# Local attention layers: inverse lengths as exp(-0.5 ln) on ScalarE in place of a square root and a reciprocal

## The edit

The square root and the reciprocal become a logarithm and an exponential, both on ScalarE, from a table set that also holds the exponential of the softmax; that set is loaded by hand at three places. The lower bound is applied by VectorE to the squared length (1e-24) ahead of the logarithm. The three inversions of the layer norms go the same way. GpSimd's code is unchanged.

```diff
+LEAST_SQUARE = 1e-24
+LOG_AND_EXP = "natural_log_exp_and_others"
...
-                def roots(t):
-                    reach(act, l, summed, 2 * t + 2)
-                    nc.scalar.activation(root[:, t % 2], length[:, t % 2], ACT.Sqrt).then_inc(rooted, 1)
+                def invert(t):
+                    reach(act, l, guarded, t + 1)
+                    nc.scalar.activation(root[:, t % 2], length[:, t % 2], ACT.Ln).then_inc(logged, 1)
+                    reach(act, l, logged, t + 1)
+                    nc.scalar.activation(inverse[:, t % 2], root[:, t % 2], ACT.Exp, scale=-0.5).then_inc(inverted, 1)
...
-                def norm_roots(g):
+                def norm_invert(g):
                     reach(act, l, norm_evened, g + 1)
-                    nc.scalar.activation(norm_root[:, cells(g)], norm_total[:, cells(g)], ACT.Sqrt).then_inc(norm_rooted, 1)
+                    nc.scalar.activation(norm_root[:, cells(g)], norm_total[:, cells(g)], ACT.Ln).then_inc(norm_logged, 1)
+                    reach(act, l, norm_logged, g + 1)
+                    nc.scalar.activation(norm_root[:, cells(g)], norm_root[:, cells(g)], ACT.Exp, scale=-0.5).then_inc(norm_inverted, 1)
...
+                nc.scalar.preload_act_table_set(LOG_AND_EXP)
                 for l in range(LAYERS):
-                    steps((square_next_q, 0), (square_k, 0), (out_q, 1), (out_k, 1), (out_p, 2), (last(first_roots), 2), (roots, 0),
+                    steps((square_next_q, 0), (square_k, 0), (out_q, 1), (out_k, 1), (out_p, 2), (last(first_invert), 2), (invert, 0),
                           (out_v, 0), (raise_p, 1), (last(lambda: square_of(0)), 1), (out_o, 2), (shift_low, 4))
                     square_of(2)
-                    norm_roots(1)
+                    norm_invert(1)
...
                         if u == NCH - LATE + 1:
-                            norm_roots(2)
+                            nc.scalar.preload_act_table_set(LOG_AND_EXP)
+                            norm_invert(2)
...
                     if l + 1 < LAYERS:
+                        nc.scalar.preload_act_table_set(LOG_AND_EXP)
                         l += 1
                         square_q(0)
...
-                def invert(t):
-                    reach(dve, l, rooted, t + 1)
-                    nc.vector.tensor_scalar(root[:, t % 2], root[:, t % 2], 1e-12, None, ALU.max).then_inc(guarded, 1)
-                    reach(dve, l, guarded, t + 1)
-                    nc.vector.reciprocal(inverse[:, t % 2], root[:, t % 2]).then_inc(inverted, 1)
+                def guard(t):
+                    reach(dve, l, summed, 2 * t + 2)
+                    nc.vector.tensor_scalar(length[:, t % 2], length[:, t % 2], LEAST_SQUARE, None, ALU.max).then_inc(guarded, 1)
...
                 for l in range(LAYERS):
-                    steps((rotate_q, 0), (lengths, 0), (rotate_k, 0), (maxima, 1), (shift, 1), (last(first_centre), 1),
-                          (invert, 0), (add, 3), (totals, 1), (even, 1), (last(second_centre), 1), (last(third_centre), 2))
-                    norm_invert(1)
+                    steps((rotate_q, 0), (lengths, 0), (guard, 0), (rotate_k, 0), (maxima, 1), (shift, 1), (last(first_centre), 1),
+                          (add, 3), (totals, 1), (even, 1), (last(second_centre), 1), (last(third_centre), 2))
```

More of the change, by code:

```diff
@@ L1298, in layers @@
         p_turned, weighed, projected = st.sem("p_turned"), st.sem("weighed"), st.sem("projected")
-        q_squared, k_squared, rooted = st.sem("q_squared"), st.sem("k_squared"), st.sem("rooted")
+        q_squared, k_squared, logged = st.sem("q_squared"), st.sem("k_squared"), st.sem("logged")
         q_out, k_out, raised = st.sem("q_out"), st.sem("k_out"), st.sem("raised")
@@ L1319, in layers @@
         lows, ups, turned, summed_up, centres = (st.sem(n) for n in ("lows", "ups", "turned", "summed_up", "centres"))
-        squared, spread, norm_evened, norm_rooted, norm_inverted = (st.sem(n) for n in ("squared", "spread", "norm_evened", "norm_rooted", "norm_inverted"))
+        squared, spread, norm_evened, norm_logged, norm_inverted = (st.sem(n) for n in ("squared", "spread", "norm_evened", "norm_logged", "norm_inverted"))
         norm_scaled, backs, outs = (st.sem(n) for n in ("norm_scaled", "backs", "outs"))
@@ L1340, in layers @@
                 (k_turned, NT), (scored, NT), (p_turned, NT), (weighed, NT), (projected, NT), (q_squared, NT), (k_squared, NT),
-                (rooted, NT), (q_out, NT), (k_out, NT), (raised, NT), (p_out, NT), (o_out, NT), (v_out, NT), (q_parts, 2 * NT),
+                (logged, NT), (q_out, NT), (k_out, NT), (raised, NT), (p_out, NT), (o_out, NT), (v_out, NT), (q_parts, 2 * NT),
                 (k_parts, 2 * NT), (summed, 2 * NT), (guarded, NT), (inverted, NT), (topped, NT), (shifted, NT), (totalled, NT),
@@ L1344, in layers @@
                 (lows, 2 * NCH), (ups, 2 * NCH), (turned, NCH), (summed_up, NCH), (centres, NCH), (squared, NCH), (spread, NCH),
-                (norm_evened, 3), (norm_rooted, 3), (norm_inverted, 3), (norm_scaled, NCH), (backs, NCH), (outs, NCH),
+                (norm_evened, 3), (norm_logged, 3), (norm_inverted, 3), (norm_scaled, NCH), (backs, NCH), (outs, NCH),
                 (lefts, len(units)), (gates, len(units)), (gelus, len(units)), (gated, len(units)), (net_summed, len(units)),
@@ L1657, in shift_low, with first_invert @@
                         low(t // 4, False)
-                def first_roots():
+                def first_invert():
                     square_of(1)
-                    norm_roots(0)
+                    norm_invert(0)
                 def square_next_q(t):
@@ L1783, in norm_even @@
                                             ALU.add).then_inc(norm_evened, 1)
-                def norm_invert(g):
-                    reach(dve, l, norm_rooted, g + 1)
-                    nc.vector.reciprocal(norm_root[:, cells(g)], norm_root[:, cells(g)]).then_inc(norm_inverted, 1)
                 def finish(c):
@@ L1808, in third_centre @@
                     spread_of(1)
-                    norm_invert(0)
                     spread_of(2)
@@ L1832, in _ @@
                             norm_even(2)
-                        if u == NCH - LATE + 1:
-                            norm_invert(2)
                         if f == 1 and c:
```

## What the kernel has to compute

```python
def l2norm(t):
    return t / jnp.maximum(jnp.linalg.norm(t, axis=-1, keepdims=True), 1e-12)

def attn_layer(x, Wqkv, qs, ksc, Wo):
    q, k, v = ...                      # x @ Wqkv, 16 heads of 64
    q = l2norm(q) * qs
    k = l2norm(k) * ksc
    q = q * cos * scale + rotate_half(q) * sin * scale
    k = k * cos * inv + rotate_half(k) * sin * inv
    out = local_attention(q, k, v)     # windows of 32 and the one before; scores * 8, mask, softmax
    return out.transpose(0, 2, 1, 3).reshape(b, n, INNER) @ Wo

def ffn_layer(x, g, bln, W1, b1, W2, b2):
    mu = x.mean(-1, keepdims=True)
    var = ((x - mu) ** 2).mean(-1, keepdims=True)
    xn = (x - mu) / jnp.sqrt(var + 1e-05) * g + bln
    a, gate = jnp.split(xn @ W1 + b1, 2, -1)
    return a * jax.nn.gelu(gate, approximate=False) @ W2 + b2

for i in range(6):
    x = attn_layer(shift_tokens(x), ...) + x
    x = ffn_layer(shift_tokens(x), ...) + x
```

## Where the time went without the edit

| | |
|---|---|
| time, median of 3 | 5277.96 us |
| profiled execution, span | 5278.8 us |
| PE busy | 4696.7 us (89%) |
| DVE busy | 3759.8 us (71%) |
| ACT busy | 3210.9 us (61%) |
| POOL busy | 2077.7 us (39%) |

### Its profile

How to read it: one execution, slowest core, us unless ns; L and a number is a source line. 1 busy time by engine, 2 the same in 40 slices (tenths; PEclk the granted TensorE clock), 3 DMA queues, 4 the chain that set the end, 5 groups by cost and what they waited for, 6 DMA issues and landing times. The chain is left out here.

```text
span 5278.8 us, 167945 instructions
## 1 busy us (share of the span) xinstructions
PE 4696.7 (89%) x74448; PEld 2832.1 (54%) x74640; DVE 3759.8 (71%) x4672; ACT 3210.9 (61%) x3953; POOL 2077.7 (39%) x1499
## 2 busy tenths in 40 slices
PE   7868997997899699998998999989999999899998
PEld 5623334443333266655666466656665566646664
DVE  5668882334788488867887688858886788768885
ACT  5537673223677467765776577756776577657764
POOL 4330000002000156644665366635664566536651
PEclk9979997998999899999999999999999999999999
DMA  0021110002011111111111111111111111111110
GB/s 22 12 67 39 40 37 32 0 0 68 24 44 42 50 38 37 37 46 34 39 38 38 39 39 37 37 41 38 38 37 45 34 39 38 43 33 39 36 37 25
DMA packets 95780, 192.85 MB, mean 37 GB/s; under 512 B 27088, under 2 KB 45520, under 8 KB 93264
## 3 DMA queue, kind: packets, MB, share of 16 engines
q1 hardware_dynamic: 95056, 182.09, 13.4%
HBM read 60.36 MB, written 15.73 MB: 14 GB/s over the span
## 5 line engine op out<-in xcount | busy, mean ns | idle before, releaser
L1847 POOL TENSOR_TENSOR part_of_layer<-part_of_layer,sine_of_layer 128x512 f32<-128x512 f32 x768 | 960.7, 1273 | 964.6 <-DVE sine_of_layer L1709 964.6
L1854 POOL TENSOR_TENSOR part_of_layer<-part_of_layer,inverse_of_layer 128x1024 f32<-128x1024 f32 x384 | 722.5, 1903 | 142.0 <-DVE inverse_of_layer L1746 142.0
L965 ACT ACTIVATE prob_of_ca<-ps 128x1024 f32<-128x1024 f32 (+3 forms) x768 | 594.0, 814 | 261.8 <-PE ps L839 196.3
L1751 DVE TENSOR_REDUCE total_of_layer<-prob_of_layer 128x16 f32<-128x1024 f32 x192 | 234.2, 1220 | 414.8 <-ACT prob_of_layer L1621 414.8
L1706 DVE TENSOR_TENSOR part_of_layer<-ps,rope 128x1024 f32<-128x1024 f32 x384 | 466.1, 1214 | 10.0 <-ACT square_of_layer L1587 10.0
L1709 DVE TENSOR_TENSOR sine_of_layer<-ps,rope 128x1024 f32<-128x1024 f32 x384 | 465.6, 1212 | 0.0
L1427 PE MATMUL ps<-qkv,shifted 128*128 128x512 f32 x768 | 382.9, 621 | 82.9 <-ACT heads_out_of_layer L1617 69.4
L857 PE MATMUL ps<-keys_of_ca,queries_of_ca 64*128 64x512 bf16 (+3 forms) x1536 | 331.1, 342 | 130.1 <-DVE top_of_ca L997 60.8
L1505 PEld LDWEIGHTS ps<-prob_t_of_layer,mixed_of_layer 64*64 64x64 f32 x12288 | 336.8, 134 | 160.0 <-issue 150.9
L1414 PE MATMUL ps<-qkv,shifted 128*128 128x512 f32 x768 | 384.6, 623 | 27.7 <-POOL values_of_layer L1857 20.3
L1516 PE MATMUL ps<-heads_out_of_layer,wo 128*128 128x128 f32 x3072 | 386.1, 280 | 13.3 <-ACT heads_out_of_layer L1617 13.0
(11 more groups left out here) (206 smaller groups left out, 9882.0 us busy)
## 6 DMA issues: line engine op xcount, KB each, us to landing
mixed_of_layer<-values_of_layer SPq DMA_DIRECT2D x636, 128.0 KB
mixed_of_layer<-values_of_layer SPq DMA_DIRECT2D x264, 64.0 KB
queries_of_ca<-q_parts SPq DMA_DIRECT2D x384, 32.0 KB
keys_of_ca<-k_parts SPq DMA_DIRECT2D x384, 32.0 KB
qkv<-in_qkv SPq DMA_DIRECT2D x6, 1536.0 KB, 6.6
q_parts<-parts_of_ci SPq DMA_DIRECT2D x16, 384.0 KB, 2.6
k_parts<-parts_of_ci SPq DMA_DIRECT2D x16, 384.0 KB, 2.6
rope<-in_rope SPq DMA_DIRECT2D x6, 1024.0 KB, 9.1
```

The costliest lines, as they stand in the source:

```text
L965: nc.scalar.activation(prob[:, i % 2, 2 * two:2 * two + 2, j:], ps[:, 2 * two:2 * two + 2, j:], ACT.Exp, scale=scale).then_inc(raised, 1)
L1847: nc.gpsimd.tensor_tensor(out, out, sine[:, side, :, (1 - to) * half:(2 - to) * half], ALU.add).then_inc(rotated, 1)
L1854: nc.gpsimd.tensor_tensor(part[:, t % 2, side], part[:, t % 2, side], by, ALU.mult).then_inc(scaled, 1)
```

## Forecast, written ahead of the run

The prediction took TensorE to set the pace in the attention stage; 5278 us less 106 us for its key product stall and 8 us at the layer ends gave 5164 us, range 5130 to 5200.

## Measured

Run time went down by 1.6%.

The changed kernel takes 5191.42 us (median of four runs, 5186.28 to 5193.88) against 5277.71 us before (median of four), a ratio of 0.9838 with a 95% interval of 0.9824 to 0.9852. That is 86 us faster, inside the predicted range, and 27 us above the predicted 5164 us.

What follows compares the result with a forecast made beforehand.

Steps and rivals of the forecast that it cites:

- The other load: ScalarE, ahead of the root in each tile: table load of 1.28 us before a 1.53 us wait; removal frees nothing.
- The gain per tile: Attention tiles, TensorE before the key product: 0.49 us stall plus 0.16 us overlap, 0.65 us at most; 100 to 112 us.
- VectorE idles 2.2 us per tile, so this costs nothing: VectorE, each attention tile: reciprocal leaves the path, guard moves ahead of the key rotation; 2.2 us idle, no cost.
- the 0.17 us booked: VectorE, each attention tile: length of the guard moved ahead of the key rotation, claimed to cost nothing.
- The rival: VectorE sets the pace with guard before rotation and maxima: no gain, about 0.2 us lost per tile, 5316 us; slower: 0.03.
- The stall that was to stay: TensorE before the mask product of L1464: 0.47 us per tile stays, since it hangs on TensorE's own transposes.
- The layer ends: At the six layer ends a hop and parts of two loads go: perhaps 1 to 2 us a layer, 8 us booked.

## Afterwards

### Why the prediction was right in direction and range, and 27 us too low

**The main cause.** The gain hangs on one table load of ScalarE per tile, the one of 1.28 us right ahead of the softmax's exponential. It made ScalarE's copy of the weighed values late, and TensorE stood still ahead of its key product in 160 of the 192 tiles, in most of them for 0.49 us. The prediction said so, and the runs show it: the changed kernel takes 5191.4 us against 5277.7 us before, and with that one load put back, everything else as changed, it takes 5283.6 us.

**The other load is worth nothing.** The prediction said that the load ahead of the root lies before a wait for TensorE. With a load put back there the kernel takes 5192.0 us.

**The gain per tile was mis-sized, and the step that failed is "VectorE idles 2.2 us per tile, so this costs nothing".** The prediction gave 0.65 us a tile, at most, to come from TensorE's stall, and 106 us for all tiles; the tiles gave 76 us. TensorE's order would have given more than it said: it runs at 14.17 us a tile, 0.75 us less than the 14.92 us before (0.49 us of stall, 0.16 us of overlap, and the key product that takes 1.72 us to the next matmul instead of 1.82). But the changed kernel runs at 14.53 us, a gain of 0.39 us. With the load gone VectorE reaches the normalisation of the probabilities while GpSimd is still scaling queries and keys by their inverse lengths, and is held until GpSimd is done: the instruction went from 1.23 to 2.16 us in the mean, 415.0 - 235.9 = 179 us in all, which the profile counts as busy. That closes a ring of two engines, each step started by the one before it: VectorE's key rotation, GpSimd's sum and scaling, the rest of the normalisation, then query rotation, lengths, the guard (the lower bound on the squared lengths) and the next key rotation. One round of it takes the 14.53 us. VectorE's idle time lies ahead of the held instruction; behind it there is none until the next key rotation, and the guard stands in that stretch. There it also took 0.39 us in the mean and not the 0.17 us booked.

Two runs show this from two sides. With the guard moved behind the key rotation alone the kernel takes 5134.1 us at 14.17 us a tile, 57 us less than the change as made. The guard in front had made that rotation start 1.50 instead of 1.13 us after the start of the last length sum, so the ring without it is an estimated 14.53 - 0.37 = 14.16 us, no longer than TensorE's order. With the guard left where it was and GpSimd's scaling of the keys cut to one head of sixteen it takes 5128.1 us, also at 14.17 us a tile, the normalisation is back at 1.22 us, and VectorE's query rotation waits for the other engines.

That the time still fell inside the range 5130 to 5200 us is in part luck: two errors of opposite sign, 0.75 us of TensorE's gain booked as 0.65 us, and 0.36 us that the ring kept back booked as nothing, partly cancel. By the second alone the estimate is 5164 + 192 x 0.36 = 5233 us, outside the range.

**Moving the inverse off VectorE is part of the gain.** The prediction booked nothing for it. With both table loads gone but the reciprocal left on VectorE, behind the softmax's maxima and their subtraction, the kernel takes 5243.1 us: GpSimd's scaling starts 0.60 us later after the rotation, and the ring of the two engines is 14.77 us. So the loads alone give 34 us, and the move of the inverse makes it 86, while that move with the load ahead of the exponential kept gives none.

**The rival had the right engine and the wrong case.** The prediction's way to a slower kernel was VectorE setting the pace with the guard in front, 5316 us. VectorE with GpSimd did set the pace, with the guard in it, but below the old period and not above it.

**The stall that was to stay did stay.** The prediction kept TensorE's wait ahead of the mask product for ScalarE's copy of the keys, and read it as 0.47 us. The weight loads of that product waited 95.0 us in all before and 95.8 us after. But in the trace of the kernel before one of its two matmuls lacks its record in every tile (192 records for 384 weight loads), and 0.47 us is the distance to the second. With both on record, in the changed kernel, TensorE waits 0.24 us there.

**The layer ends** were forecast at 8 us. The stretches between layers and the tail gave 12.1 + 1.8 = 13.9 us. Most of this hangs on the load ahead of the exponential too and not on the layer norms: the stretches between layers, 555.0 us before and 542.9 us after, take 559.0 us with that load put back, 543.8 us with the load ahead of the logarithm put back, and 545.0 us in the run without the tiles' loads that kept the layer norms' square roots.

With the load ahead of the exponential put back the kernel was to take 5255 to 5280 us and took 5283.6 us, slightly more than the kernel before; which of the small extras does that (the second exponential, the guard) was not tried.

**What a table load costs.** In the kernel before the copy of values ended at 3310.26, the load ahead of the exponential began at 3310.28 and the exponential at 3311.57, with nothing in between; the load took 1283 ns in the mean of 186. The Trainium skill, "ScalarE: Activation LUTs", section "What ACT_TABLE_LOAD costs", gives 1283 ns for a load and about 1380 ns of draining beside it. The trace agrees with the first figure and not with the second, so the measurement decides. The Trainium skill, "ScalarE: Activation LUTs", section "Table sets: the hidden batching unit", says that one set holds both logarithm and exponential; the trace agrees, no load falls between two tiles of a layer in the changed kernel.

### What to carry to other kernels

A table load of ScalarE costs what stands behind it in that engine's order: look at what ends the engine's next wait before counting it. When a stall of the leading engine is taken away, another ring of engines may be only a few tenths of a microsecond shorter, so close that ring too: add up the work between two passes of the same step on each pair of engines, held time included. Here the two engines' ring was 14.77 us with the reciprocal on VectorE, only 0.15 us shorter than the kernel's period before the change. And an engine's idle share says nothing for an instruction that is put into a stretch of it without idle time: the guard, 0.17 us by itself, cost 57 us in front of the key rotation.

### What the runs showed of the hardware that was not expected

A VectorE multiplication with both inputs in SBUF (the normalisation, 128x1024, 1.22 us by itself) that starts while GpSimd is in the second instruction of its scaling ends 1.08 us after that instruction ends, wherever in it the multiplication started: its mean duration was 1.22, 1.53, 2.16 and 2.61 us in four of the kernels, as more of it fell under the scaling. The held time is shown as busy and not as a wait. In the kernel before it started 0.02 us ahead of the end and was not lengthened. With both loads gone and the reciprocal left on VectorE three tiles stand out, where it started just ahead of the second GpSimd instruction: in two, started less than 0.01 us apart, it was held to the end of that instruction and took 2.97 and 2.98 us; in the third, started 0.025 us ahead, it took its 1.22 us and GpSimd's instruction took 2.97 us instead of 1.90. This agrees with the Trainium skill, "SBUF — State Buffer", section "SBUF: two separate sides", which calls the port pair of VectorE and GpSimd an exclusive lock held for a whole instruction.

VectorE's subtraction of the maxima, whose one input is in PSUM (128x1024), took 1.22 us also where GpSimd worked through most of it, as in 186 tiles of the changed kernel. The guard (128x32, one SBUF input) took 0.17 us where GpSimd was free and 0.39 us in the mean where GpSimd's sum was running; it ended 0.04 us after the sum did.
